# One signal a step from TensorE in the expert stage, and products two steps apart

### What is the reference?

```python
hg = jnp.einsum('ecd,efd->ecf', expert_in, w_gate)
hu = jnp.einsum('ecd,efd->ecf', expert_in, w_up)
expert_out = jnp.einsum('ecf,edf->ecd', jax.nn.silu(hg) * hu, w_down)
...
sparse = jax.ops.segment_sum(fg[:, None] * expert_out.reshape(-1, D), dst, num_segments=N + 1)[:N]
return shared_out + sparse.reshape(B, S, D)
```

### What was edited?

TensorE's four signals of the expert stage (one behind each part of a step) become one, `step_done`, behind the last product of the step. The lag of `up` goes from 1 step to 2, of `turn_hh` from 2 to 4, of `down` from 3 to 6; the parts of ScalarE and VectorE that follow them get the same lags. The waits that the single signal implies are left out. The order within a step was `turn_e`, `up`, `down`, `turn_hh`; now it is `turn_e`, `up`, `turn_hh`, `down`. The numbers of buffers stay.

```diff
--- before.py
+++ after.py
@@ -909,6 +909,7 @@
     GR = GA
     ES = 4
     EI = 8
+    UP, TURN, DOWN = 2, 4, 6
     C1, C2 = GSTEPS[0][1], GSTEPS[1][1]
     early = ExitStack()
 
@@ -1035,7 +1036,7 @@
                  "dk_r", "zk_r", "idx_r", "which_r", "goal_r", "token_r", "ex_r", "d6_r", "e6_r", "s6_r", "den_r", "rden_r", "row_r",
                  "th_r", "sa_r", "hs_r", "sh_done", "h4_r",
                  "early_v", "early_p", "late_v", "late_p", "tab_ready", "tail_z",
-                 "xet_done", "xeT_r", "geu_done", "the_r", "ae_r", "hh_r", "ht_done", "hT_r", "dn_done", "match_r", "found_r", "gi_r", "idxy_r", "yo_r",
+                 "step_done", "xeT_r", "the_r", "ae_r", "hh_r", "hT_r", "match_r", "found_r", "gi_r", "idxy_r", "yo_r",
                  "h4k_in", "add1_r", "add2_r", "add3_r", "ot_r"):
         n[name] = sem(name)
     h1_in = [sem(f"h1_in{i}") for i in range(2)]
@@ -1162,7 +1163,7 @@
 
             def load_rows(q, slot, rnd):
                 rows = entries(SP, tin, TG * q, TG, ZR)
-                after(sp, n["xet_done"], q - ES + 1)
+                after(sp, n["step_done"], q - ES + 1)
                 after(sp, n["found_r"], q - ES + 1)
                 for j, row in enumerate(rows):
                     sp.dma_start(xin[:, slot, j, :], xed[bass.ds(row, 128), :]).then_inc(xin_in[slot], 16)
@@ -1327,7 +1328,7 @@
                 after(pe, n["xeT_r"], q - 1)
                 for j in range(TG):
                     last = pe.transpose(eT_[slot % 2][:, j * 128:(j + 1) * 128], xin[:, slot, j, 0:D], ident[:, :])
-                last.then_inc(n["xet_done"], 1)
+                return last
 
             def up(q, slot, rnd):
 
@@ -1338,7 +1339,7 @@
                 for j, e in enumerate(experts):
                     last = pe.matmul(eG[slot % 2][:, j * 128:(j + 1) * 128], xeT[:, slot % 2, j, :],
                                      wgu[:, bass.ds(e, 1), :].rearrange("p o f -> p (o f)"), start=True, stop=True)
-                last.then_inc(n["geu_done"], 1)
+                return last
 
             def turn_hh(q, slot, rnd):
                 pe.wait_ge(n["hh_r"], q + 1)
@@ -1346,7 +1347,7 @@
                 pe.nop(nofuse=True)
                 for j in range(TG):
                     last = pe.transpose(eH[slot % 2][0:F, j * 128:(j + 1) * 128], hh[:, slot % 2, j, :], ident[:, :])
-                last.then_inc(n["ht_done"], 1)
+                return last
 
             def down(q, slot, rnd):
                 experts = entries(PE, texp, TG * q, TG, NE - 1)
@@ -1356,7 +1357,15 @@
                 for j, e in enumerate(experts):
                     last = pe.matmul(eO[slot % 2][:, j * D:(j + 1) * D], hT[:, slot % 2, j, :],
                                      wdt[:, bass.ds(e, 1), :].rearrange("p o f -> p (o f)"), start=True, stop=True)
-                last.then_inc(n["dn_done"], 1)
+                return last
+
+            def expert_step(i, u):
+
+                for lag, part in ((0, turn_e), (UP, up), (TURN, turn_hh), (DOWN, down)):
+                    q = ES * i + (u - lag)
+                    if not isinstance(q, int) or 0 <= q < NQ:
+                        last = part(q, (u - lag) % ES, i + (u - lag) // ES)
+                last.then_inc(n["step_done"], 1)
 
             def lists_early():
 
@@ -1398,7 +1407,7 @@
             lists_late()
             pe.wait_ge(n["tab_ready"], 2)
             pe.wait_ge(n["s_wt"], 32 * NE)
-            pipeline(pe, 0, NQ, [(0, turn_e), (1, up), (3, down), (2, turn_hh)], ES)
+            stretch(pe, 0, NQ + DOWN, DOWN + ES, NQ - 1, ES, expert_step)
 
         @block.scalar
         def _(a):
@@ -1477,19 +1486,18 @@
                 a.activation(e6[:, 0:tiles_of(g), :], d6[:, 0:tiles_of(g), :], ACT.Exp).then_inc(n["e6_r"], 1)
 
             def copy_xe(q, slot, rnd):
-                a.wait_ge(n["xet_done"], q + 1)
-                after(a, n["geu_done"], q - 1)
+                a.wait_ge(n["step_done"], q + 1)
                 a.activation(xeT[:, slot % 2, :, :].rearrange("p j d -> p (j d)"), eT_[slot % 2][:, :], ACT.Copy)\
                     .then_inc(n["xeT_r"], 1)
 
             def tanh_e(q, slot, rnd):
-                a.wait_ge(n["geu_done"], q + 1)
+                a.wait_ge(n["step_done"], q + UP + 1)
                 after(a, n["ae_r"], q - 1)
                 a.activation(the[:, slot % 2, :, :], eG[slot % 2][:, :].rearrange("p (j f) -> p j f", j=TG)[:, :, 0:F],
                              ACT.Tanh, scale=0.5).then_inc(n["the_r"], 1)
 
             def copy_y(q, slot, rnd):
-                a.wait_ge(n["dn_done"], q + 1)
+                a.wait_ge(n["step_done"], q + DOWN + 1)
                 a.wait_ge(n["gi_r"], q + 1)
                 if not isinstance(q, int) or q >= ES:
                     a.wait_ge(yo_out[slot % ES], 16 * TG * (2 * rnd + slot // ES))
@@ -1500,7 +1508,7 @@
 
             braid(a, 0, WHOLE[1], LATE, [('r', 1, halves(tanh)), ('b', 0, norm_q), ('b', 1, root_x), ('r', 0, root_r), ('b', 0, copy_q),
                               ('b', 1, copy_x), ('r', 1, probs), ('b', 1, expo), ('r', 0, halves(copy_x4))], 0, GR)
-            pipeline(a, 0, NQ, [(0, copy_xe), (1, tanh_e), (3, copy_y)], EI)
+            pipeline(a, 0, NQ, [(0, copy_xe), (UP, tanh_e), (DOWN, copy_y)], EI)
 
         @block.vector
         def _(v):
@@ -1839,12 +1847,11 @@
                 v.scalar_tensor_tensor(ae[:, :, :], the[:, half, :, :], 1.0, gu[:, :, 0:F], ALU.add, ALU.mult)\
                     .then_inc(n["ae_r"], 1)
                 v.wait_ge(n["ae_r"], q + 1)
-                after(v, n["ht_done"], q - 1)
+                v.wait_ge(n["step_done"], q + TURN - 1)
                 v.tensor_tensor(hh[:, half, :, :], ae[:, :, :], gu[:, :, F:2 * F], ALU.mult).then_inc(n["hh_r"], 1)
 
             def copy_hT(q, slot, rnd):
-                v.wait_ge(n["ht_done"], q + 1)
-                after(v, n["dn_done"], q - 1)
+                v.wait_ge(n["step_done"], q + TURN + 1)
                 v.tensor_copy(hT[:, slot % 2, :, :].rearrange("p j d -> p (j d)"), eH[slot % 2][0:F, :])\
                     .then_inc(n["hT_r"], 1)
 
@@ -1889,9 +1896,9 @@
                     v.wait_ge(ot_out[slot], 16 * rnd)
                 v.tensor_tensor(ot[:, slot, 0:nj, :], y[:, :, 0, :], y[:, :, 2, :], ALU.add).then_inc(n["ot_r"], 1)
 
-            hidden = [(1, act_e), (2, copy_hT), (0, pick)]
+            hidden = [(UP, act_e), (TURN, copy_hT), (0, pick)]
             pipeline(v, 0, NQ, hidden, EI, end=SUMS - 1)
-            weave(v, SUMS - 1, NQ + 2, NQ, hidden, EI, SUMS - 1, [(0, add_up)], NS)
+            weave(v, SUMS - 1, NQ + TURN, NQ, hidden, EI, SUMS - 1, [(0, add_up)], NS)
             pipeline(v, 0, GR, [(0, add_up)], begin=NS, end=C2)
             for g in range(C2, GR):
                 add_up(g, g % 2, g // 2)
```

### Where does the old version spend its time?

One profiled execution on the slowest core, in us unless ns is written; L12 is line 12 of the kernel. 1 busy time (PEld: TensorE's weight loads), 2 busy tenths in 40 slices (PEclk: granted clock), 3 DMA queues, 4 the chain that ended last, 5 costly groups with the idle time before them and its releaser, 6 DMA issues. The chain is left out here.

```text
span 3458.9 us, 62954 instructions
## 1 busy us (share of the span) xinstructions
PE 2560.2 (74%) x14076; PEld 1896.6 (55%) x14077; DVE 2182.7 (63%) x7761; ACT 1569.5 (45%) x4283; POOL 2427.1 (70%) x2518
## 2 busy tenths in 40 slices
PE   5999995877777777777677467877877777877772
PEld 4877774444434443444444346666766666766661
DVE  5999997567666666666676544444444444577773
ACT  5988885444434444344344223333333333333331
POOL 4777771067777777777677777777777777777774
PEclk8999997565555666655665578889789888688885
DMA  7878872122322323323323244444444444699994
GB/s 291 285 263 266 275 259 78 35 86 92 102 92 93 101 90 99 95 89 99 93 91 102 80 117 133 127 126 115 112 113 113 113 111 112 223 306 305 309 287 164
DMA packets 401886, 522.43 MB, mean 151 GB/s; under 512 B 65596, under 2 KB 329490, under 8 KB 390514
## 3 DMA queue, kind: packets, MB, share of 16 engines
q1 hardware_dynamic: 318546, 373.60, 36.2%
q0 software_dynamic: 83232, 147.75, 12.3%
HBM read 257.02 MB, written 264.08 MB: 151 GB/s over the span
## 5 line engine op out<-in xcount | busy, mean ns | idle before, releaser
L1098 POOL DMA_INDIRECT xed<-xr,idxs x1014 | 997.0, 983 | 445.4 <-issue 301.8
L1107 POOL DMA_INDIRECT ytk<-yo,idxy x1080 | 1049.7, 972 | 332.3 <-issue 329.3
L1497 ACT ACTIVATE yo<-wide,gi 128x128 f32<-128x128 f32 x1080 | 307.8, 368 | 836.6 <-DMA ytk<-yo,idxy 804.0
L1357 PE MATMUL wide<-wdt,hT 64*128 x2160 | 370.2, 321 | 173.6 <-DVE hT L1848 172.1
L1839 DVE SCALAR_TENSOR_TENSOR ae<-the,bank 128x256 f32<-128x256 f32 x270 | 113.4, 420 | 581.8 <-ACT the L1488 576.3
L1339 PE MATMUL bank<-wgu,xeT 128*128 x2160 | 374.0, 328 | 127.8 <-ACT xeT L1482 125.8
L1357 PEld LDWEIGHTS wide<-wdt,hT 64*128 64x128 f32 x2160 | 312.2, 220 | 224.6 <-issue 221.4
L1339 PEld LDWEIGHTS bank<-wgu,xeT 128*128 128x128 f32 x2160 | 333.6, 236 | 171.8 <-issue 171.2
L1272 PE MATMUL wide<-xn,e 128*128 128x128 f32 (+3 forms) x1024 | 250.5, 365 | 43.2 <-ACT e L1425 43.2
L594 POOL TENSOR_TENSOR weff<-w,gam 128x384 f32<-128x384 f32 x338 | 268.7, 829 | 10.5 <-DMA tokb<-in_tokb 9.1
L1261 PE MATMUL bank<-xnT 128*128 128x169 f32 (+1 forms) x512 | 203.0, 525 | 42.0 <-ACT xnT L1415 42.0
(11 more groups left out here) (334 smaller groups left out, 4999.6 us busy)
## 6 DMA issues: line engine op xcount, KB each, us to landing
xin<-xed SPq DMA_DIRECT2D x1080, 74.0 KB
ytk<-zeros SPq DMA_DIRECT2D x42, 1536.0 KB, 9.6
yg<-ytk SPq DMA_DIRECT2D x42, 1536.0 KB
xs<-in_xcol SPq DMA_DIRECT2D x42, 1280.0 KB, 6.7
ytk<-yo,idxy POOLq DMA_INDIRECT x1080
xed<-xr,idxs POOLq DMA_INDIRECT x1014
H<-in_ximg SPq DMA_DIRECT2D x4, 2704.0 KB, 22.4
h1d<-H SPq DMA_DIRECT2D x42, 256.0 KB, 9.5
```

Source lines behind the costliest of these rows:

```text
L1098: p.indirect_dma_start(xed[:, :], bass.IndirectOffsetOnAxis(ap=idxs[:, slot, j, k:k + 1], axis=0), xr[:, slot, j, :], None).then_inc(scat[ ...
L1107: p.indirect_dma_start(ytk[:, :], bass.IndirectOffsetOnAxis(ap=idxy[:, slot, j:j + 1], axis=0), yo[:, slot % ES, j, :], None)\
L1357: last = pe.matmul(eO[slot % 2][:, j * D:(j + 1) * D], hT[:, slot % 2, j, :], wdt[:, bass.ds(e, 1), :].rearrange("p o f -> p (o f)"), star ...
L1497: last = a.activation(yo[:, slot % ES, j, :], eO[slot % 2][:, j * D:(j + 1) * D], ACT.Copy, scale=gi[:, slot, j, 0:1])
```

### How long did it take before?

| what | value |
|---|---|
| median of three runs | 3464.45 us (3459.06 to 3465.75) |
| profiled execution, its own time | 3460.73 us |
| its span in the trace | 3458.9 us |
| busy over the span: TensorE, VectorE, ScalarE, GpSimd | 74%, 63%, 45%, 70% |
| granted TensorE clock, mean | 0.744 |
| 2700 to 2800 us: TensorE, VectorE, ScalarE, GpSimd busy, DMA share | 75.72, 42.03, 37.14, 75.90 us, 0.41 |
| 3200 to 3300 us (with sums): the same | 73.45, 75.81, 37.32, 76.83 us, 0.98 |
| first spread, end of the last | 2041.77 us, 3420.5 us |
| first load of a sum, first add of it | 2972.0 us, 2984.2 us |
| TensorE steps right after the fill (transposes at 2040.22, 2043.19, 2046.16) | 2.97 us each |

### Faster or slower?

The edit hardly moved the run time (+0.22%).

The changed kernel takes 3472.87 us (median of 28 runs), the kernel before 3465.59 us (28 runs): 7.3 us or 0.22% slower, ratio 1.0022 with a 95% interval of 1.0015 to 1.0029. The profiled execution took 3465.96 us, its span is 3464.1 us.

A forecast was written before the change was run, and what follows sets the result against it. The prediction took GpSimd's spreading to set the pace, so a first spread 8.5 us later moves the end one for one, with 0 to 6 us allowed at step 194. It forecast 3473.5 us, between 3467 and 3484.

The forecast's parts named there:

- the later first spread: At the start of the stage: the first spread moves from 2041.77 to about 2050.3 us, 8.5 us later.
- GpSimd as the pace: Steady part, 2100 to 2950 us: GpSimd never waits, 5.04 us a group; fewer signals or more room don't shorten it.
- The size of the fill: Stage start: group 6 loaded about 2043.5 us, then some 3.5 us of TensorE and 1.0 us of ScalarE before `copy_y`.
- The risk where the sums begin: At step 194: SyncE waits for old spreads, VectorE about 12 us for the first sum's load; 0 to 6 us allowed.
- The other side: In the sums: adds fall differently against GpSimd's issues, win back most of 15 us, end near 3458 us; faster 4%.

### Why was the prediction right?

The prediction was 3473.5 us, 9 us above the median known then, 8.5 of them the later first spread; measured were 3472.87 us against 3465.59, slower by 7.3 us (5.2 to 10.0 by the interval).

**The main cause.** The first group's result comes later, since its last product now stands in the pipeline's step 6 and not in step 3, and GpSimd, which sets the pace of the stage from its first spread to its last, starts that much later and makes none of it up. From the first load of rows to the first spread it took 17.72 and 17.11 us in two traces of the kernel before, 24.96 and 25.11 us in two of the kernel after. The means are 7.6 us apart, which is 0.22% of the time, the measured 0.22%.

**Which part of the change does it.** The two parts were run by themselves. With the lags of 2, 4 and 6 alone and all four signals kept, the first spread came 23.84 us after the first load, 6.4 above the mean of before, and the kernel took 3473.57 us, ratio 1.0031 (1.0019 to 1.0042). With the single signal and the new order within a step alone, and the lags put back to 1, 2 and 3, this fill (first load to first spread) was 19.16 us and the kernel took 3466.97 us, ratio 1.0004 (0.9994 to 1.0013), no difference that can be told. With lags of 2, 3 and 4 the fill was 20.72 us and the ratio 1.0017 (1.0008 to 1.0026). So the cost belongs to the lags; what the signal and the order cost, 1.7 us of fill above the mean of before, is below what the times resolve.

**GpSimd as the pace.** The prediction said that fewer signals and more room between products can't shorten the steady part, because GpSimd issues four indirect DMAs a group without ever waiting, 5.04 us, while TensorE could do a step in 2.97. Shown: between 2100 and 2950 us both kernels made 674 issues with 205.5 us of gaps, 0.30 us each. When both kernels were cut to two issues a group, the time fell to 3058.28 us and 3072.71 us and a step to 3.25 and 3.27 us. That also shows that the change has no hidden value on TensorE: at a step of 3.25 us it was already busy for 96% of the time in the kernel before.

**The size of the fill.** The first group's last product comes in the step that begins with the transposes of group 6. These were forecast 19.5 us after the first load, by SyncE's rate of seven groups in 17.44 us; they came after 18.98 us. TensorE's step from there was put at 3.5 us and took 3.28. From the end of the product to the first spread 3.3 us were allowed, and it was 2.70, since ScalarE's two parts ahead of the result took 0.8 us and its own part and GpSimd's start the rest. Together 26.3 us were forecast and 25.0 measured.

**The risk where the sums begin.** 0 to 6 us were allowed for GpSimd running dry at step 194, when SyncE has to wait for old spreads and VectorE for the load of the first sum. It cost nothing: from 2960 to 3400 us no issue of GpSimd in the changed kernel had more than the usual 0.30 us ahead of it. The forecast counted on 19 to 24 us of work queued at GpSimd. That was too much, and the change made it less. Between 2960 and 3010 us the result of a group lay ready for at least 10.7 us before its spread in the kernel before, and for at least 4.5 us in the changed one. VectorE now waits 457.4 us (2100 to 2950 us) for a free slot of `idxy`, whose eight slots a pipeline of six steps uses up first, so it gets less far ahead. It was still enough, and that owes something to luck: the reason given in the forecast doesn't carry it.

**The other side.** A win in the sums, through adds that fall better against GpSimd's issues, did not come. From the first to the last spread it took 1377.74 and 1380.99 us before, 1379.99 and 1380.90 after: the two kernels overlap, within 3.3 us.

**What stays open.** With the lags alone the kernel was 0.31% slower, and the fill explains 0.18%; with lags of 2, 3 and 4 it was 0.17%, and the fill explains 0.10%. The traces show where an execution can lose this (the stage began anywhere from 2018.66 to 2032.20 us, and the spreading took up to 1382.93 us) but not that it goes with the change. One more thing goes with the lags: TensorE's granted clock over a whole run was 0.729 to 0.734 on average in the three kernels with longer lags, and 0.745 and 0.746 in the kernel before and with the signal alone. No run shows that this costs time, and the changed kernel, at 0.734, has nothing left over to explain.

### What carries over to other kernels?

First find which engine sets the pace of a pipeline, and look whether it ever waits. If it never does, more distance between the stages of the other engines can't speed it up, and the time that each further step puts in front of its first piece of work is added to the end: a pipeline should be no deeper than it takes to keep that engine fed. And a deeper pipeline uses up every ring of buffers that spans it; which ring is full first can change without any change in the time.

### What did the runs show of the hardware?

GpSimd's issues of an indirect DMA took 954 to 981 ns between 2060 and 2950 us in the first traces of both kernels, and up to 1359 and 1362 ns from 2960 us on, where VectorE adds up sums. The timeline of the kernel before, where the first sum begins (GpSimd's issues and VectorE's adds):

```profile
2983.47 0.96 POOL L1107 DMA_INDIRECT ytk<-yo,idxy  x1 [0.30 <-issue]
...
2984.22 1.97 DVE L1874 TENSOR_TENSOR yg<-yg 128x384 f32<-128x384 f32 x4
2984.73 1.35 POOL L1107 DMA_INDIRECT ytk<-yo,idxy  x1 [0.30 <-issue]
...
2986.22 0.69 DVE L1877 TENSOR_TENSOR yg<-yg 128x512 f32<-128x512 f32 x1
2986.39 1.35 POOL L1107 DMA_INDIRECT ytk<-yo,idxy  x1 [0.30 <-issue]
...
2986.83 0.68 DVE L1885 TENSOR_TENSOR yg<-yg,h3s 128x512 f32<-128x512 f32 x1
...
2987.62 0.69 DVE L1890 TENSOR_TENSOR h<-yg 128x512 f32<-128x512 f32 x1
2988.05 1.09 POOL L1107 DMA_INDIRECT ytk<-yo,idxy  x1 [0.30 <-issue]
...
2989.44 0.96 POOL L1107 DMA_INDIRECT ytk<-yo,idxy  x1 [0.30 <-issue]
```

The two issues that lie within the adds take 1.35 us, the one at their end 1.09, and the next is at 0.96 again. In that trace 88 of the 1080 issues took more than 1 us, and every one of them overlapped such an add; the 937 that overlapped none took 978 ns at most, those between 2960 and 3400 us included. Over the whole stage the issues took 1049.7 us where 1080 at 958 ns would be 1034.6, so some 15 us go to this, and 17 to 18 us in the two traces of the changed kernel. The Trainium skill, page "GPSIMD Engine Reference", section "1. Specifications", says that GpSimd's ways into SBUF are shared with VectorE, with contention from VectorE instructions that have two inputs in SBUF. The adds are such instructions, and the trace agrees by the 0.39 us that each of the two issues gained. The length is not given by that rule alone: VectorE's products of 0.17 and 0.21 us that look up a group's tokens (`match`, `found`) also have two inputs in SBUF, and the issues beside them, up to 2950 us, stayed at 978 ns or less. The DMA engines are busier in the sums too, but the issues between two adds are back at 0.96 us; no run here took the adds away.

The granted clock of TensorE was 1.00 between 2100 and 2550 us with half of the spread, when TensorE was busy for 96 and 95% (2.4 GHz). With the whole of it, when TensorE waited in each step, it was 0.84 before the change and 0.82 after it between 2100 and 2950 us, between the two levels. So in these runs the engine that waited for the pace of another was also given a lower clock, and it cost nothing, since GpSimd set the pace. In the fill the clock was 0.50 (1.2 GHz) up to 2034 us in the first trace of the changed kernel, and 1.00 from 2036 us on, after TensorE had gone from waiting for loads to being busy all the time; the eight products of `up` took 1.91 us in the last step at the lower level and 1.12 to 1.15 us in the next three. The three steps that the change puts ahead of the first result fall mostly on the higher level.
